# Mask products as separate calls, and new orders for four engines, in a two-layer conditioned transformer

**Profiler page.** How to read it: one execution, slowest core, us unless ns; L and a number is a source line. 1 busy time by engine, 2 the same in 40 slices (tenths; PEclk the granted TensorE clock), 3 DMA queues, 4 the chain that set the end, 5 groups by cost and what they waited for, 6 DMA issues and landing times.

```text
span 143.2 us, 3277 instructions; the slowest of 8 cores (139.8 to 143.2 us)
## 1 busy us (share of the span) xinstructions
PE 129.0 (90%) x1270; PEld 112.2 (78%) x1270; DVE 83.3 (58%) x172; ACT 76.9 (54%) x138; POOL 65.2 (46%) x94
## 2 busy tenths in 40 slices
PE   7999959999876899999999999999559999799991
PEld 6798826679535699999999689789347999799990
DVE  0544455672399833784674986777894157870323
ACT  3000795568844898670749737324438975018700
POOL 4100109961669199640507990103700090967580
PEclk9999985999999999988999899999995999889988
DMA  4799999994002710000230000003000000004102
GB/s 108 202 287 300 276 345 259 325 328 174 7 2 29 206 68 0 0 0 9 68 79 5 0 0 0 5 0 76 5 0 0 0 5 0 2 0 114 37 0 73
DMA packets 5623, 12.15 MB, mean 85 GB/s; under 512 B 584, under 2 KB 3432, under 8 KB 5608
## 3 DMA queue, kind: packets, MB, share of 16 engines
q1 hardware_dynamic: 5608, 11.94, 28.1%
HBM read 11.40 MB, written 0.54 MB: 83 GB/s over the span
## 4 chain that ended last, share of the span: by engine, by line
PE 64%; DVE 10%; issue 9%; ACT 8%; DMA 4%; POOL 3%; SPq 1%; DVEq 0%; ACTq 0%; POOLq 0%
PE b_mlp L645 8%; PE b_hid L398 8%; PE b_att L568 5%; PE b_mlp L654 5%; PE b_hid L402 4%; PE b_att L535 4%; PE b_turn L604 4%; DMA stage<-in_pieces 4%; PE b_hid L390 4%; PE b_att L587 3%; PE b_att L398 2%; PE b_att L575 2%; DVE xn L882 2%; PE b_mlp L456 2%; PE b_turn L409 2%
## 5 line engine op out<-in xcount | busy, mean ns | idle before, releaser
L1068 POOL TENSOR_TENSOR htlo<-hid,hthi 128x256 fp32r<-128x256 f32 x16 | 11.6, 745 | 20.3 <-ACT hthi L768 20.3
L762 ACT ACTIVATE hid<-b_hid,consts 128x256 f32<-128x256 f32 x32 | 13.3, 471 | 10.4 <-PE b_hid L402 8.7
L727 ACT ACTIVATE prob<-prob 128x512 f32<-128x512 f32 x16 | 9.9, 631 | 12.3 <-DVE prob L925 12.3
L918 DVE TENSOR_REDUCE top<-b_att 128x16 f32<-128x1024 f32 x8 | 9.7, 1218 | 2.8 <-PE b_att L568 2.8
L985 DVE TENSOR_TENSOR htlo<-hid,hthi 128x512 fp32r<-128x512 f32 x8 | 7.0, 880 | 6.5 <-ACT hthi L768 6.5
L568 PE MATMUL b_att<-kheads,qt 64*64 64x256 f32 x128 | 9.1, 406 | 1.7 <-DVE kheads L913 1.4
L398 PE MATMUL b_hid<-nrm1hi,w11hi 128*128 128x256 f32 x32 | 8.9, 299 | 1.8 <-issue 1.8
L925 DVE TENSOR_TENSOR prob<-b_att,top 128x512 f32<-128x512 f32 x16 | 10.4, 680 | 0.1
L768 ACT ACTIVATE hthi<-hid 128x512 fp32r<-128x512 f32 x16 | 10.1, 633 | 0.4
L575 PE MATMUL b_att<-consts,prob 128*128 128x128 f32 x64 | 10.0, 306 | 0.3 <-ACT prob L727 0.3
L742 ACT ACTIVATE vpairs<-b_att 64x512 f32<-64x512 f32 x6 | 3.7, 609 | 12.1 <-PE b_att L535 12.0
(11 more groups left out here) (166 smaller groups left out, 356.6 us busy)
## 6 DMA issues: line engine op xcount, KB each, us to landing
stage<-in_pieces SPq DMA_DIRECT2D x8, 512.0 KB, 11.7
ring<-in_pieces SPq DMA_DIRECT2D x5, 512.0 KB, 18.7
wvo<-in_pieces SPq DMA_DIRECT2D x2, 512.0 KB, 13.9
gate<-gates_dram SPq DMA_DIRECT2D x8, 128.0 KB, 3.6
row<-in_rows SPq DMA_DIRECT2D x1, 640.0 KB, 15.4
stage<-in_pieces SPq DMA_DIRECT2D x2, 256.0 KB, 5.2
wqk<-in_pieces SPq DMA_DIRECT2D x1, 512.0 KB, 6.8
xinA<-in_x SPq DMA_DIRECT2D x1, 256.0 KB, 3.0
```

The costliest lines, as they stand in the source:

```text
L727: act.activation(prob[:, t, r], prob[:, t, r], ACT.Exp, scale=SCORE_SCALE[u.layer])\
L762: act.activation(hid[:, jp % 2, e, :], b_hid[jp % 2][:, e * G:(e + 1) * G], ACT.Gelu, bias=c_(f"b1{u.layer}", 2 * jp + e)).then_inc(s["h_f ...
L918: dve.tensor_reduce(top[:, t, :, :].rearrange("p r h -> p (r h)"), b_att[t][:, :].rearrange("p (h k) -> p h k", k=S), AX.X, ALU.max)\
L1068: op = pool.tensor_tensor(ht[1][:, j, :], hid[:, jp % 2, e], raw(ht[0][:, j, :]), ALU.subtract)
```

**Old kernel.**

| what | value |
|---|---|
| median of 3 runs | 144.65 us (144.16 to 145.3) |
| the profiled execution: its own time | 145.02 us |
| span of its slowest core | 143.2 us (cores: 139.8 to 143.2) |
| TensorE matmul busy | 129.0 us, 90% of the span |
| VectorE, ScalarE, GpSimd busy | 83.3, 76.9 and 65.2 us |
| chain that ended last | PE 64%, DVE 10%, issue 9%, ACT 8%, DMA 4%, POOL 3% |

**Task.**

```python
def layer(x, cond, ...):            # run twice: layer 0, then layer 1
    normed = layernorm(x) * (1 + scale(cond)) + shift(cond)
    q, k, v = normed @ wq + bq, normed @ wk + bk, normed @ wv + bv   # 16 heads of 16
    scores = einsum("blhd,bmhd->bhlm", q, k) / scale
    scores = where(key_padding_mask, -inf, scores)      # layer 0 only
    y = einsum("bhlm,bmhd->blhd", softmax(scores), v)
    x = x + gate * (y @ wo + bo)                        # gate: layer 1 only
    normed = layernorm(x) * (1 + scale2(cond)) + shift2(cond)
    return x + gate2 * (gelu(normed @ w1 + b1) @ w2 + b2)
# x: (64, 64, 256) float32; hidden width 1024; scale, shift and gate are products of cond
```

**Change tried.** The two mask products of a score tile were the first instructions of `scores`, behind its waits for masked keys and queries. They are now a call of their own, `mask_product`, that waits for the mask rows and for what frees the bank. Its place in TensorE's list is ahead of `scores`, for the first unit ahead of a block of conditioning products as well. The lists of all four compute engines are laid out anew: the same calls, apart from `mask_product`, in another order. The list of the DMA queue stays.

In the extract, of each old list only the first line stands (the rest is in the kernel above), and the new lists of ScalarE and VectorE are cut at the end.

```diff
@@ -538,6 +538,23 @@
                                            start=(k == 0), stop=(k == C - 1))
                 mm.then_inc(s["v_mm"], 1)
 
+            def mask_product(t, u):
+
+                if u is A0:
+                    pe.wait_ge(s["mask_set"], RT)
+                    pe.wait_ge(s["rows_set"], 1)
+                    if t == 0:
+                        await_unit(pe, "k_done", u, per=C, k=C)
+                    else:
+                        await_unit(pe, "q_done", u, per=C, k=C)
+                        await_unit(pe, "vpairs_done", u, per=2, k=2)
+                await_last(pe, "y_taken", u, per=T, k=t + 1)
+                for r in range(RT):
+                    rows_ = slice(64 * r, 64 * r + 2)
+                    keys_ = mask_add[rows_, u.stream * T + t, :].unsqueeze(1).broadcast_to([2, RH, S])
+                    pe.matmul(att(t, r), seq_rows[rows_, :, :].rearrange("p j q -> p (j q)"), keys_,
+                              start=True, stop=False)
+
             def scores(t, u):
 
                 if t == 0:
@@ -546,20 +563,12 @@
                     await_unit(pe, "q_done", u, per=C, k=C)
 
                     await_last(pe, "y_taken", u, per=T, k=1)
-                    if u is A0:
-                        pe.wait_ge(s["mask_set"], RT)
-                        pe.wait_ge(s["rows_set"], 1)
                 else:
                     if u is not B0:
 
                         await_unit(pe, "vpairs_done", u, per=2, k=2)
                     await_last(pe, "y_taken", u, per=T)
                 masked = u.layer == 0
-                for r in range(RT) if masked else []:
-                    rows_ = slice(64 * r, 64 * r + 2)
-                    keys_ = mask_add[rows_, u.stream * T + t, :].unsqueeze(1).broadcast_to([2, RH, S])
-                    pe.matmul(att(t, r), seq_rows[rows_, :, :].rearrange("p j q -> p (j q)"), keys_,
-                              start=True, stop=False)
                 for c in range(C):
                     for r in range(RT):
                         for j in range(2):
@@ -657,27 +666,27 @@
-            warm_up(34); first_scale(); first_shift(); turn_normed(0, A0); warm_up(16); keys(A0); values(A0)
...
+            warm_up(34); warm_up(16); turn_normed(0, A0); first_scale(); first_shift(); bias_row(0); keys(A0)
+            values(A0); queries(A0); turn_normed(0, B0); mask_product(0, A0); adaptive("ada2"); scores(0, A0)
+            mask_product(1, A0); scores(1, A0); keys(B0); queries(B0); turn_probs(0, 0, A0); turn_probs(0, 1, A0)
+            turn_probs(1, 0, A0); turn_rows("ada2"); turn_probs(1, 1, A0); weighted(0, A0); weighted(1, A0)
+            turn_y(0, A0); values(B0); turn_y(1, A0); attention_out(0, A0); attention_out(1, A0); adaptive("c0")
+            mask_product(0, B0); scores(0, B0); turn_rows("c0"); mask_product(1, B0); scores(1, B0); adaptive("c1")
+            turn_probs(0, 0, B0); turn_probs(0, 1, B0); turn_rows("c1"); weighted(0, B0); turn_normed(1, A0)
+            turn_probs(1, 0, B0); bias_row(1); turn_probs(1, 1, B0); adaptive("c2"); hidden(0, A0); weighted(1, B0)
+            turn_y(0, B0); hidden(1, A0); turn_y(1, B0); attention_out(0, B0); attention_out(1, B0); turn_rows("c2")
+            hidden(2, A0); hidden(3, A0); mlp_out_hi(0, A0); mlp_out_hi(1, A0); turn_normed(1, B0); mlp_out_hi(2, A0)
+            mlp_out_hi(3, A0); mlp_out_lo(A0); hidden(0, B0); hidden(1, B0); hidden(2, B0); turn_normed(0, A1)
+            mlp_out_hi(0, B0); hidden(3, B0); keys(A1); queries(A1); values(A1); scores(0, A1); mlp_out_hi(1, B0)
+            mlp_out_hi(2, B0); scores(1, A1); mlp_out_hi(3, B0); mlp_out_lo(B0); turn_probs(0, 0, A1)
+            turn_probs(0, 1, A1); turn_probs(1, 0, A1); turn_probs(1, 1, A1); weighted(0, A1); weighted(1, A1)
+            turn_normed(0, B1); turn_y(0, A1); turn_y(1, A1); attention_out(0, A1); attention_out(1, A1); values(B1)
+            keys(B1); queries(B1); turn_normed(1, A1); scores(0, B1); scores(1, B1); hidden(0, A1)
+            turn_probs(0, 0, B1); turn_probs(0, 1, B1); hidden(1, A1); turn_probs(1, 0, B1); turn_probs(1, 1, B1)
+            weighted(0, B1); weighted(1, B1); turn_y(0, B1); turn_y(1, B1); attention_out(0, B1); attention_out(1, B1)
+            hidden(2, A1); hidden(3, A1); mlp_out_hi(0, A1); mlp_out_hi(1, A1); mlp_out_hi(2, A1); turn_normed(1, B1)
+            mlp_out_hi(3, A1); mlp_out_lo(A1); hidden(0, B1); hidden(1, B1); hidden(2, B1); hidden(3, B1)
@@ -767,23 +776,23 @@
-            take_values(A0); take_keys(A0); take_queries(A0); condition(); key_head(A0); split_hi("w10a")
...
+            take_keys(A0); take_values(A0); condition(); key_head(A0); take_queries(A0); split_hi("w10a")
+            split_hi("w10b"); split_hi("w20a"); exponent(0, 0, A0); exponent(0, 1, A0); exponent(1, 0, A0)
+            exponent(1, 1, A0); take_probs(0, 0, A0); take_probs(0, 1, A0); take_probs(1, 0, A0); take_probs(1, 1, A0)
+            take_keys(B0); take_queries(B0); take_turned_y(0, A0); take_turned_y(1, A0); take_values(B0); key_head(B0)
+            split_hi("w20b"); split_hi("qk1"); exponent(0, 0, B0); exponent(0, 1, B0); take_probs(0, 0, B0)
+            take_probs(0, 1, B0); split_hi("w11a"); exponent(1, 0, B0); exponent(1, 1, B0); take_probs(1, 0, B0)
+            norm_hi(1, A0); take_probs(1, 1, B0); gelu(0, A0); take_turned_y(0, B0); take_turned_y(1, B0)
+            hidden_hi(0, A0); gelu(1, A0); hidden_hi(1, A0); gelu(2, A0); hidden_hi(2, A0); gelu(3, A0)
+            hidden_hi(3, A0); norm_hi(1, B0); split_hi("w11b"); split_hi("w21a"); gelu(0, B0); split_hi("w21b")
+            hidden_hi(0, B0); gelu(1, B0); hidden_hi(1, B0); norm_hi(0, A1); gelu(2, B0); take_keys(A1); key_head(A1)
+            hidden_hi(2, B0); take_queries(A1); gelu(3, B0); take_values(A1); hidden_hi(3, B0); exponent(0, 0, A1)
             exponent(0, 1, A1); exponent(1, 0, A1); exponent(1, 1, A1); take_probs(0, 0, A1); take_probs(0, 1, A1)
...
@@ -985,26 +994,26 @@
-            stats(0, A0); one_plus_scale(); variance(0, A0); normed(0, A0); first_scale(); first_shift()
...
+            stats(0, A0); variance(0, A0); one_plus_scale(); normed(0, A0); first_scale(); times_scale(0, A0)
+            first_shift(); plus_shift(0, A0); stats(0, B0); variance(0, B0); mask_row(); key_heads(A0); normed(0, B0)
+            times_scale(0, B0); plus_shift(0, B0); take_rows("ada2"); bias_row(0); maxima(0, A0); shifted(0, 0, A0)
+            maxima(1, A0); shifted(0, 1, A0); shifted(1, 0, A0); shifted(1, 1, A0); adaptive("ada2"); take_y(0, A0)
+            take_y(1, A0); key_heads(B0); residual(0, A0); stats(1, A0); variance(1, A0); take_rows("c0")
+            maxima(0, B0); adaptive("c0"); shifted(0, 0, B0); shifted(0, 1, B0); take_rows("c1"); maxima(1, B0)
+            normed(1, A0); shifted(1, 0, B0); shifted(1, 1, B0); times_scale(1, A0); adaptive("c1"); plus_shift(1, A0)
+            take_gate("c1"); bias_row(1); norm_lo(1, A0); take_y(0, B0); take_y(1, B0); take_rows("c2")
+            residual(0, B0); stats(1, B0); adaptive("c2"); variance(1, B0); hidden_lo(1, A0); normed(1, B0)
+            hidden_lo(3, A0); times_scale(1, B0); plus_shift(1, B0); norm_lo(1, B0); residual(1, A0); stats(0, A1)
             variance(0, A1); normed(0, A1); times_scale(0, A1); plus_shift(0, A1); hidden_lo(1, B0); norm_lo(0, A1)
-            key_heads(A1); hidden_lo(3, B0); maxima(0, A1); shifted(0, 0, A1); maxima(1, A1); shifted(0, 1, A1)
-            shifted(1, 0, A1); shifted(1, 1, A1); residual(1, B0); stats(0, B1); variance(0, B1); normed(0, B1)
-            take_y(0, A1); take_y(1, A1); times_scale(0, B1); plus_shift(0, B1); norm_lo(0, B1); gated(0, A1)
-            residual(0, A1); stats(1, A1); variance(1, A1); normed(1, A1); key_heads(B1); times_scale(1, A1)
-            maxima(0, B1); plus_shift(1, A1); shifted(0, 0, B1); norm_lo(1, A1); maxima(1, B1); shifted(0, 1, B1)
-            shifted(1, 0, B1); shifted(1, 1, B1); take_y(0, B1); take_y(1, B1); hidden_lo(1, A1); gated(0, B1)
-            residual(0, B1); stats(1, B1); variance(1, B1); normed(1, B1); hidden_lo(3, A1); times_scale(1, B1)
-            plus_shift(1, B1); norm_lo(1, B1); gated(1, A1); hidden_lo(1, B1); hidden_lo(3, B1); gated_last(0)
-            residual_last(0); gated_last(1); residual_last(1)
@@ -1075,15 +1084,14 @@
-            constants(); inverse_root(0, A0); inverse_root(0, B0); split_lo("w10a", 0); split_lo("w10a", 1)
...
+            constants(); inverse_root(0, A0); inverse_root(0, B0); split_lo("w10a", 0); base(0, A0)
+            split_lo("w10a", 1); split_lo("w10b", 0); split_lo("w10b", 1); split_lo("w20a", 0); inverse_root(1, A0)
+            split_lo("w20a", 1); split_lo("w20b", 0); split_lo("w20b", 1); base(0, B0); base(1, A0); split_lo("qk1", 0)
+            split_lo("qk1", 1); split_lo("w11a", 0); split_lo("w11a", 1); hidden_lo(0, A0); inverse_root(1, B0)
+            hidden_lo(2, A0); inverse_root(0, A1); hidden_lo(0, B0); hidden_lo(2, B0); base(1, B0); base(0, A1)
```

(58 more changed lines are left out.)

**Predicted.** The prediction took the kernel to be bound by TensorE, with its 14.2 us idle time and low clock to be won. Gains of 2 + 1 + 0.8, near 3.8 us, led to 141.0 us, range 138.6 to 144.0 us.

**After the run.** Faster: a run takes 3.6% less time than it did.

The changed kernel took 139.3 us, against 144.4 us for the old one beside it: a ratio of 0.964 with a 95% interval of 0.952 to 0.975. The medians are over all runs; the ratios leave out one of the four runs in the first set (149.4 us, with two cores at a mean clock of 0.83) and two of the five in the second (150.6 and 142.7 us), as they lie over 1.5% above the fastest of their kernel.

The account below looks back on a forecast made before the run.

Parts of the forecast that it names:

- The hole ahead of the first scores, and the later start: First 38 us: mask products and conditioning block fill TensorE's wait for A0's masked keys; net of later start about 2 us.
- 1.4 us filled: TensorE's 1.74 us wait for A0's masked keys: mask products (0.4 us) and conditioning block (about 1.0 us) go into it.
- 1.2 us of clock: Behind that wait, at a granted clock of 0.65, B0's keys took 3.17 us, not 1.99; 1.2 us counted back.
- 0.9 us of later start: A0's keys begin about 0.9 us later, behind all 50 warm-up products, the turned input and the bias row.
- 1.0 us of bias row work: The bias row stands ahead of the first keys, so its 1.0 us of work is no longer to do afterwards.
- The clock: Low-clock stretch behind the wait for A0's masked keys: with the hole closed, 1.2 us counted back.
- The stretch from 38.6 to 50 us: VectorE nearly full, TensorE idle 2.4 us: interleaved conditioning and score blocks bring back only about 1 us.
- The last part: Layer 1: shift of the second norm goes ahead of a 1.23 us maximum, ending the hidden product's 1.78 us wait; 0.8 us.
- turning y uncovered: Layer 1, B1: its softmax ends when it did and turning y is now uncovered, costing about 1 us.
- The way to the other side: Clock falls ahead of the first keys; keys, values, queries slow, about 1.2 us each: 147.5 us; slower by over 1%: 0.07.
- the sum (3.8 us): Whole kernel: 2 us in the first 38 us, 1 us between 38.6 and 50 us, 0.8 us in layer 1.

**Why the prediction was right, and where it was not.**

The prediction was 141.0 us, with a range of 138.6 to 144.0 us, and faster by over 1% at 0.79; measured were 139.3 and, on a second chip, 140.3 us, from 144.4 and 144.2. The main cause is order: waits of TensorE are filled at the first scores (1.8 us at full clock) and around the attention of stream B in layer 1 (B1; 1.9 us), with 0.15 us lost between them: 3.5 of the 4.7 to 5.2 us won. The rest, 1 to 1.5 us, is clock that no longer falls behind such waits. Both were named in the prediction. One step failed and one was half its size.

- **The hole ahead of the first scores, and the later start (about 2 us won with the clock).** Right. The forecast was that the first mask products and a block of conditioning products, put into TensorE's wait for the masked keys of stream A in layer 0 (A0), win more than the later start costs. The first keys start later by 1.0 us (mean of eight cores, 11.77 to 12.78 us; 0.9 was forecast), and from there to the attention output of A0 full-clock cores need 2.6 us less: 20.97 us against 23.58. Net 1.8 us without the clock. The terms that the prediction names here (1.4 us filled, 1.2 us of clock, 0.9 us of later start) give 1.7 us, and 2.7 us with the 1.0 us of bias row work that it calls saved; it took 2. With only the conditioning block moved into the hole the old kernel won 0.6 us there, with only the mask products 0.3 us. The wait did not vanish: 1.23 us for the queries are left of it, as the new list of ScalarE takes the queries behind the copy of the masked keys.
- **The clock (1.2 us back).** Right in kind. In the old kernel the clock between 18.5 and 27 us was 0.71 to 0.91 on seven of eight cores, in the changed one 1.00 on all. On five of the seven it fell to half behind the wait, which cost about 1.6 us (25.2 us from the first keys to the attention output in place of 23.6); on cores 1 and 2 it was 0.81 before the wait began, which the order does not explain. The slowest core gives the time, so what counts is that some core falls. Full-clock cores span 139.8 us in the old kernel and about 136.1 us in the changed one, so some 3.5 to 3.7 us of the gain is order; by the ratios the times fell by 5.2 and 4.7 us on the two chips, so about 1 to 1.5 us came from the clock. That the mask products' early place has a part in it is shown by putting the first one's wait back alone: 1.4 to 2.0 us slower on the same chip, of which 0.3 us is order.
- **The stretch from 38.6 to 50 us (1 us won).** Wrong; this is the step that failed. The forecast was that about 1 of 2.4 us of idle TensorE comes back by the interleaved conditioning and score blocks. From the attention output of A0 to that of A1 full-clock cores need 55.15 us against 55.00, and to that of B0 19.07 us against 18.73: nothing came back. VectorE was the limit there, as the prediction itself read, and became fuller, 11.41 of 11.90 us. Its new list puts the gate rows and the bias row ahead of the low part of the norm that the first hidden product needs. The chain of the changed kernel runs through them:

```profile
46.37 0.81 DVE gate_rows L853
...
47.21 0.71 DVE gate_rows L853
...
47.95 0.42 DVE row L953
48.38 0.70 DVE nrm1lo L915
...
49.12 0.51 PE b_hid L402 x2
```

  TensorE's interleaved blocks only cut its idle time into other pieces: between the attention outputs of A0 and B0 it waits 2.4 us in three pieces in the old kernel, the longest 1.34 us, and 2.3 us in five in the changed one, the longest 0.79 us. That VectorE's order is what held the stretch up was read from the chain and not tried by a run.

  The pieces matter for the clock all the same. In the old kernel it fell to half behind the 1.35 us wait on four of eight cores, and they needed 19.4 to 19.5 us between the two outputs. First core 4, at full clock, then core 5:

```profile
42.78 0.64 PE L456 MATMUL b_mlp<-stage,silu_cond 128*32 128x128 f32 x16 [1.34 <-DVE adapt L812]
...
44.25 1.04 PE L575 MATMUL b_att<-consts,prob 128*128 128x128 f32 x8
```

```profile
43.68 0.65 PE L456 MATMUL b_mlp<-stage,silu_cond 128*32 128x128 f32 x16 [1.35 <-DVE adapt L812]
...
45.25 1.91 PE L575 MATMUL b_att<-consts,prob 128*128 128x128 f32 x8
```

  With the old order of this stretch the clock fell in it on 13 of 32 cores (the old kernel, and the old kernel with one of three parts of the change). With the new order, behind the new first part, it fell on none of 40 in five profiled runs. So on the cores that fell, which tend to be the slowest, this stretch did give back 0.4 us or so, by the clock and not by filled idle time.
- **The last part (0.8 us won).** Right in kind, mis-sized. The forecast was that the hidden product no longer waits for a shift that stood behind a maximum; that wait did fall, from 1.78 to 0.53 us. The part measured 1.9 us in the changed kernel, and 1.8 us with that part alone in the old one, where the whole kernel went from 144.2 to 142.1 us. The forecast subtracted 1 us for turning y uncovered; its wait is 0.45 us. And it left out two holes that the same reordering filled: with the second hidden block between the transposes of the probabilities the waits for the exponentials, 1.2 us on a full-clock core of the old kernel, are gone, and the last turned norm, awaited for 0.8 to 0.95 us before, now waits for nothing. Against it, the wait for B1's masked keys grew from 1.37 to 1.98 us, and the first hidden block now waits 0.5 us in its middle for the low part of the norm.
- **The way to the other side (the clock falls ahead of the first keys).** It did not turn the result, but it exists and costs. Its price was put at a time of 147.5 us, which its own terms do not give: three times 1.2 us and 0.9 us on 144.65 us are 149.2 us. The bias row now waits for its weights, and on one core of eight in one profiled run of the changed kernel the clock fell behind that wait and the keys took 2.91 us in place of about 1.9. That core ended at 138.2 us, the others at 136.2 to 136.8, and it alone set the time of that run. Two of eight cores fell in the same stretch in each of two other runs that begin with the same lists. Besides two runs of about 150 us the changed kernel ran three times in 138.3 to 138.6 us and four times in 139.9 to 142.7 us, and in each of the four one lone core, with a mean clock of 0.975 or 0.976, ended 1.3 to 3.9 us behind the others. Only one of the four was profiled, so that the bias row's wait is behind all of them is not shown, nor was a run made with the bias row back in its old place.

So that the sum (3.8 us) came near the measurement (4.7 to 5.2 us) is partly luck: two errors, 1 us too much in the middle and 1 us too little at the end, cancel, and what is left is what order and clock gave in the first part beyond the 2 us.

**What to carry to other kernels.**

When every core runs alone and the slowest gives the time, split a gain into order and clock by comparing only cores at full clock, and count on the clock what the unluckiest core loses. A wait of under 2 us on TensorE can cost more behind it than in it: with the first mask product's wait put back, cores that all waited 1.65 us went from the first keys to the attention output of A0 in 21.2 us at full clock, and in 24.4 us on the two that lost most. So even the mask products, 0.4 us of work that needs none of the awaited data, were worth placing in it. Where another engine is full, reordering TensorE's list gave nothing at full clock: look first at what that engine does ahead of the awaited result. Cutting one long wait into short ones can still keep the clock up.

**What the runs showed of the hardware.**

The clock fell or stayed behind one and the same wait of 1.65 us, on different cores of one run; behind waits of 1.5 to 1.9 us for the first scores it fell to half on two to five of eight cores in four kernels and on none in one, and behind 1.2 us on none of sixteen. Behind the pair of waits of 0.4 and 1.35 us ahead of the second conditioning block of the old order it fell on 13 of 32, and behind one of 1.01 us for weights on one core, while another core waited 1.40 us there and kept its clock. So the length of a wait does not settle it. The Trainium skill, in "TensorE: Matmul & The Clock Gate", section "What's actually happening", says that the gate is set by how busy the engine has been recently; the traces agree in that it was behind waits that products ran at half speed (the scores that took 1.99 us in place of 1.09).

Half clock is not always paid for. Between 97 and 106 us four cores of the changed kernel had a mean clock of 0.81. On two of them the 32 scores took 2.6 and 2.7 us in place of 1.96, but from one attention output to the next they needed 21.74 and 21.75 us, as the full-clock core did (21.74); on the other two the scores took 3.5 us and it was 22.4 us. On the profiled core, one of the first two, VectorE was busy for 8.93 of these 9.00 us.

VectorE's masked-key copies slowed down beside GpSimd's work. Three masked-key copies took 1.28 us with GpSimd idle and 2.67 us beside its weight splitting. VectorE's timeline of core 0:

```profile
15.57 1.28 DVE L922 TENSOR_SCALAR kheads<-kt,consts 128x512 f32<-128x512 f32 x3 [0.67 <-ACT kt L717]
...
95.98 2.67 DVE L922 TENSOR_SCALAR kheads<-kt,consts 128x512 f32<-128x512 f32 x3
```

GpSimd's at the second place:

```profile
95.87 3.37 POOL L1037 TENSOR_TENSOR w21lo<-ring,w21hi 128x256 fp32r<-128x256 f32 x4
```

GpSimd's new list splits these weights at that very time, and the copies end later, which is the masked keys' longer wait; in the old kernel, beside 1.81 us of GpSimd's work, they took 2.22 us. In the old kernel with the mask products as separate calls, three cores with copies of 1.75 us waited 0.90 us for them, four with 2.22 us waited 1.38 us and one with 2.77 us waited 1.92 us. The Trainium skill, in "GPSIMD Engine Reference", section "1. Specifications", says that GpSimd shares its SBUF interfaces with VectorE, with contention where VectorE's instruction is in a two-port performance mode or has two inputs in SBUF. The trace agrees in that the copies, which have one such input, took longer beside GpSimd's work, with the figures above; in which mode they ran it does not show.
